# GpSimd joins the halves of the input norm's row statistics (one core, Mamba block with AdaLN)

## The chip, the cores and the metric

One core of one Trainium2 chip runs the whole program. The metric is the device time of one execution in microseconds, as a median of several executions. The profile is of one other execution, so its own time stands beside the median below.

## The reference, cut to what matters

The input is `x`, 4 batches of 1024 tokens with 256 features. The part that the change touches is the double layer norm ahead of the first projection:

```python
h = _layernorm(x, axis=-1) * (1 + ca) + sa          # AdaLN, per batch
# inside the attention-like block:
h = _layer_norm(h, norm_w, norm_b)
xr = h @ in_proj_w                                  # 256 -> 2 * 512
xs = silu(conv(xr[..., :512])); res = xr[..., 512:]
delta = softplus(...);  y = selective_scan(xs, delta, A, B, C, D)
x = x + ga * ((y * silu(res)) @ out_proj_w + residual)
# then a second AdaLN, a router over 8 experts, and one expert's two-layer network per batch
```

Each norm needs a mean and a variance over the 256 features of every token. The selective scan is a recurrence over the tokens with 16 states per channel, 512 channels.

## The kernel before, in words

The tokens are cut into 8 sections of 512 tokens (`NSEC`, numbered S or k from 0). A section's scan has 16 slots, one per state, so there are 128 slots (`i`). A slot has four positions (`p`), one per 128 channels; a section has 64 positions.

In each slot GpSimd makes `h = du * B` as two `product` calls of 128x1024 (L564), ahead of VectorE; ScalarE makes exp(delta * A) into PSUM (L678); VectorE runs four scans (L944) over them in place; TensorE transposes `h` (L1162) and VectorE adds `C * h` into `y` in three tiles (L954). The fourth token tile goes another way: GpSimd multiplies it into `z` (L573, `scale_tile`) and TensorE turns and sums it (L1170). `h` has three buffers (`HB`), so GpSimd can be at most about two slots ahead. The scan of slot 14 at p = 2 needs the second product of slot 14; TensorE's `turn_z(12)` comes ahead of the transposes of slot 13 in its order and needs GpSimd's `z` of slot 12.

All other work is put between these by hand. `PRE_POS` gives each preparation step of section k a position, counted from the start of section k - 1; a negative number lies in section k - 2. Every engine walks through the same positions and issues its part in that order, and the engines meet only at semaphores. For k = 2 to 7 the steps that matter here are:

- `ln1`, `ln1b` (positions 25, 26 of section k - 2): VectorE takes `bn_stats` (L928) of four tiles of 128 tokens, two and two. One `bn_stats` of 256 values leaves six numbers, two triples (count, mean, squared deviations) for the two halves of the row. Then, after a wait on the last of them, `bn_aggr` (L933) joins the halves into mean and variance, once for each tile: four instructions.
- `ln1_rs` (position 28): GpSimd adds eps (L580) and takes the power -0.5 (L582), on 128x4 values.
- `ln2a`, `ln2b` (position 33): VectorE normalizes and modulates: four `scalar_tensor_tensor` at L996 and four at L1002.
- `ln2s`, `ln2sb` (position 44): `bn_stats` and `bn_aggr` of the result, for the second norm.
- `ln2_rs` (position 47): GpSimd makes scale and bias of the second norm (L588, L589, L591, L593).
- `hn` (position 58): ScalarE applies them (L715).

In section k - 1 GpSimd also has, for the section k, `delta0`, `du0`, `delta1`, `du1` at positions 45, 47, 51 and 53 (L606, L610, 128x1024 each). So in sections 1 to 5 the `ln2_rs` of one section and the `delta`/`du` of the next lie close together on GpSimd. Section 0 has its steps ahead of the loop (`HEAD_POS`), section 1 has its norms there too (`FIRST_POS`). In even sections from 2 on VectorE also picks the expert in small steps (`select`, L1086 to L1107).

The second AdaLN (`x1`, `st_a`, `mv_a`) uses the same helper `stats` with other tiles and is left as it is.

Of the kernel before, what the change touches and what calls it, by code (L numbers as in the profile page):

```python
# [8 lines left out]
ALU = mybir.AluOpType  # L9
# [3 lines left out]
P = 128  # L13
NB, L, D = 4, 1024, 256
# [6 lines left out]
JT = TL // P  # L21
# [102 lines left out]
def build(nc, x, norm_w, norm_b, in_proj_w, conv_w, conv_b, x_proj_w, dt_proj_w, dt_proj_b, A_log, D_param,  # L124
          out_proj_w, Wp1, bp1, Wp2, bp2, W1, b1, W2, b2, Wo, bo, c, wmod, out):
    ctx = ExitStack()
    with ctx:
        def sb(name, shape, dt=F32):
            return ctx.enter_context(nc.sbuf_tensor(name, shape, dt))

        def sem(name):
            return ctx.enter_context(nc.semaphore(name))
# [61 lines left out]
        sres = sb("sres", [P, 2, KI, TL])  # L194
        st_p = sb("st_p", [P, JT, 6])
        mv_p = sb("mv_p", [P, JT, 2])
        rs_p = sb("rs_p", [P, 4, JT])


        yg_c = sb("yg_c", [P, KI, CH])  # L200
# [14 lines left out]
                      for n in ("pA", "pH", "pp")]  # L215
# [17 lines left out]

        s_x, s_prow, s_pch, s_pst, s_prs, s_hm, s_hn = (sem("s_x"), sem("s_prow"), sem("s_pch"), sem("s_pst"),
                                                        sem("s_prs"), sem("s_hm"), sem("s_hn"))
        s_nrm, s_yl, s_hl = sem("s_nrm"), sem("s_yl"), sem("s_hl")
        s_hxm, s_hx, s_hxd, s_move, s_pp, s_ppf = (sem("s_hxm"), sem("s_hx"), sem("s_hxd"), sem("s_move"), sem("s_pp"),
                                                   sem("s_ppf"))
# [299 lines left out]
        def _(gp):  # L538
# [35 lines left out]
                                 c_bc[:, j // 2 % 2, j % 2:j % 2 + 1, :].to_broadcast((P, KI, P)), ALU.mult).then_inc(s_z, 1)  # L574

            def pre(step, k):
                if step == "ln1_rs":
                    wait(gp, s_hn, 2 * k)
                    gp.wait_ge(s_pst, 2 * k + 1)
                    gp.tensor_tensor(rs_p[:, 0, :], mv_p[:, :, 1], eps_c[:, :], ALU.add).then_inc(s_prs, 1)  # L580
                    gp.wait_ge(s_prs, 2 * k + 1)
                    gp.tensor_tensor(rs_p[:, 1, :], rs_p[:, 0, :], mhalf[:, :], ALU.pow).then_inc(s_prs, 1)  # L582
                if step == "ln2_rs":

                    gp.wait_ge(s_pst, 2 * k + 2)
                    gp.wait_ge(s_prs, 2 * k + 2)
                    wait(gp, s_nrm, 4 * k)
                    gp.tensor_tensor(rs_p[:, 0, :], mv_p[:, :, 1], eps_c[:, :], ALU.add).then_inc(s_nrm, 1)  # L588
                    gp.tensor_tensor(rs_p[:, 2, :], zero_c[:, :], mv_p[:, :, 0], ALU.subtract).then_inc(s_nrm, 1)  # L589
                    gp.wait_ge(s_nrm, 4 * k + 1)  # L590
                    gp.tensor_tensor(rs_p[:, 1, :], rs_p[:, 0, :], mhalf[:, :], ALU.pow).then_inc(s_nrm, 1)  # L591
                    gp.wait_ge(s_nrm, 4 * k + 3)
                    gp.tensor_tensor(rs_p[:, 3, :], rs_p[:, 2, :], rs_p[:, 1, :], ALU.mult).then_inc(s_nrm, 1)  # L593
# [313 lines left out]
        def _(dve):  # L907
# [16 lines left out]
            def stats(src, st, mv, s_chain, chain, s_done, second):  # L924

                n = st.shape[1]
                for j in range(n // 2, n) if second else range(n // 2):
                    last = nc.vector.bn_stats(st[:, j, :], src[:, j, :])  # L928
                if second:
                    last.then_inc(s_chain, 1)  # L930
                    dve.wait_ge(s_chain, chain)
                    for j in range(n):
                        last = nc.vector.bn_aggr(mv[:, j, :], st[:, j, :])  # L933
                    last.then_inc(s_done, 1)
# [49 lines left out]
            def pre(step, k):  # L984
# [12 lines left out]
                                                              pre_row[:, 0:D], ALU.subtract, ALU.mult)  # L997
                    last.then_inc(s_pch, 1)
                if step == "ln2b":
                    dve.wait_ge(s_pch, 3 * k + 2)  # L1000
                    for j in range(JT):
                        last = nc.vector.scalar_tensor_tensor(hm_of(k)[:, j, :], hm_of(k)[:, j, :], rs_p[:, 1, j:j + 1],  # L1002
                                                              pre_row[:, D:2 * D], ALU.mult, ALU.add)
                    last.then_inc(s_hm, 1)
# [450 lines left out]
```

## Time and profile before

| | us |
|---|---|
| median of 3 executions | 1167.92 |
| lowest, highest | 1166.26, 1174.42 |
| the profiled execution | 1172.57 |
| its span, first to last instruction | 1170.8 |
| VectorE busy | 1014.8 (87%) |
| GpSimd busy | 924.7 (79%) |
| TensorE matmuls busy | 930.1 (79%) |
| ScalarE busy | 718.7 (61%) |

The busy shares are averages over a head of some 60 us, eight sections, and a tail of some 60 us. VectorE is the fullest engine, but three others are close, and each engine runs in a fixed order: what one microsecond on an engine costs depends on which engine is late at that place. In the rows PE is TensorE, DVE is VectorE, ACT is ScalarE, POOL is GpSimd.

### The profile page before, as it was taken

How to read it: one execution, taken by the hardware profiler on the slowest of the kernel's cores; microseconds unless marked ns; L12 is line 12 of the kernel's file. 1: busy time of each engine (PE TensorE's matmuls, PEld its weight loads, DVE VectorE, ACT ScalarE, POOL GpSimd, SP SyncE). 2: the span in 40 equal slices, each digit the busy share in tenths (PEclk: the TensorE clock that was granted, in tenths of full speed). 3: DMA queues.
4: the chain of work that ended last, by engine and by line, in shares of the span. 5: the costliest groups of instructions: out<-in, count | busy, mean ns of one | idle time of the engine just before them, and what ended most of it. 6: DMA issues, size and time to landing. Idle time of an engine off the chain costs nothing.

```text
span 1170.8 us, 13994 instructions
## 1 busy us (share of the span) xinstructions
PE 930.1 (79%) x4280; PEld 628.8 (54%) x4280; DVE 1014.8 (87%) x1306; ACT 718.7 (61%) x1161; POOL 924.7 (79%) x578
## 2 busy tenths in 40 slices
PE   4978667778688887978888897978888897667778
PEld 1344345435364466636665475636665475555666
DVE  3788989999999899999989999999989799989710
ACT  1464685557546876568666876568666866456342
POOL 5189799979998798869988798879988798769200
PEclk9988887988879898989899898989899898978889
DMA  5023211310153213221143202321133212311011
GB/s 152 9 80 95 81 46 46 117 46 24 45 163 104 83 37 104 90 72 47 55 131 121 84 32 100 99 73 41 56 117 108 83 55 86 126 72 36 1 45 36
DMA packets 64827, 87.79 MB, mean 75 GB/s; under 512 B 15722, under 2 KB 52590, under 8 KB 63726
## 3 DMA queue, kind: packets, MB, share of 16 engines
q1 hardware_dynamic: 61570, 86.89, 23.1%
q8 instruction: 35, 0.57, 0.2%
q10 hardware_dynamic: 3184, 0.02, 0.2%
q14 instruction: 38, 0.31, 0.1%
HBM read 70.80 MB, written 16.09 MB: 74 GB/s over the span
## 4 chain that ended last, share of the span: by engine, by line
PE 42%; DVE 18%; issue 17%; ACT 12%; POOL 9%; ACTq 1%; DMA 0%; DVEq 0%; POOLq 0%; SPq 0%
PE pH L1162 7%; DVE h L944 7%; DVE y L954 6%; PE pp L1235 5%; PE pp L1266 5%; POOL h L564 4%; PE pq L1332 4%; PE pq L1319 3%; PE pq L1374 2%; PE pY L1170 2%; ACT pA L678 2%; PE pp L1248 2%; PE pA L1319 1%; ACT L671 1%; POOL z L573 1%
## 5 line engine op out<-in xcount | busy, mean ns | idle before, releaser
L564 POOL TENSOR_TENSOR h<-du,b_bc 128x1024 f32<-128x1024 f32 x256 | 602.8, 2364 | 81.5 <-PE pH L1162 43.9
L678 ACT ACTIVATE pA<-delta,A_c 128x512 f32<-128x512 f32 x512 | 350.7, 692 | 201.1 <-DVE h L944 200.1
L1162 PE MATMUL pH<-ident,h 128*128 128x128 f32 x1536 | 258.4, 297 | 115.8 <-DVE y L954 79.4
L944 DVE TENSOR_TENSOR_SCAN h<-pA,carry,h 128x512 f32<-128x512 f32 x256 | 322.0, 1273 | 12.2 <-ACT pA L678 11.6
L944 DVE TENSOR_TENSOR_SCAN h<-pA,h 128x512 f32<-128x512 f32 x256 | 307.3, 1213 | 27.5 <-ACT pA L678 25.6
L954 DVE SCALAR_TENSOR_TENSOR y<-pH,C_t,y 128x512 f32<-128x512 f32 x384 | 281.2, 732 | 29.4 <-PE pH L1162 28.6
L1162 PEld LDWEIGHTS pH<-ident,h 128*128 128x128 f32 x1536 | 193.7, 152 | 205.4 <-DVE y L954 110.3
L573 POOL TENSOR_TENSOR z<-h,c_bc 128x512 f32<-128x512 f32 x128 | 163.0, 1273 | 47.8 <-DVE h L944 47.8
L1235 PE MATMUL pp<-hnT,w_in 128*128 128x512 f32 x248 | 124.6, 613 | 7.6 <-ACT hnT L725 4.1
L1248 PE MATMUL pp<-xpre,diag_w 128*128 128x512 f32 x224 | 108.5, 594 | 0.0
L1170 PEld LDWEIGHTS pY<-ident,z 128*128 128x128 f32 x512 | 69.2, 153 | 50.1 <-issue 28.1
L1170 PE MATMUL pY<-ident,z 128*128 128x128 f32 x512 | 85.6, 294 | 12.5 <-POOL z L573 12.5
L1266 PE MATMUL pp<-xs,w_x 128*128 128x512 f32 (+1 forms) x120 | 71.6, 741 | 20.6 <-ACT xs L768 20.6
L1319 PE MATMUL pq<-h2T,w 128*128 128x256 f32 x192 | 58.2, 432 | 9.1 <-ACT h2T L860 3.8
L1332 PE MATMUL pq<-g,w 128*128 128x256 f32 x192 | 59.4, 449 | 3.7 <-ACT g L832 3.7
L1235 PEld LDWEIGHTS pp<-hnT,w_in 128*128 128x128 f32 x248 | 42.5, 197 | 32.0 <-issue 22.1
L1266 PEld LDWEIGHTS pp<-xs,w_x 128*128 128x128 f32 (+1 forms) x120 | 22.4, 204 | 55.7 <-issue 53.9
L1319 PEld LDWEIGHTS pq<-h2T,w 128*128 128x128 f32 x192 | 38.0, 215 | 21.3 <-ACT h2T L860 7.3
L1374 PE MATMUL pq<-w_out,yg_c 128*128 128x256 f32 x176 | 45.5, 386 | 3.7 <-DVE x L1071 3.7
L1248 PEld LDWEIGHTS pp<-xpre,diag_w 128*128 128x128 f32 x224 | 37.3, 190 | 20.0 <-issue 19.7
L1332 PEld LDWEIGHTS pq<-g,w 128*128 128x128 f32 x192 | 39.8, 224 | 14.0 <-ACT g L832 9.0
L743 ACT COPY sres<-pp 128x512 f32<-128x512 f32 x32 | 18.7, 585 | 44.4 <-PE pp L1235 44.3
(214 smaller groups left out, 1192.1 us busy)
## 6 DMA issues: line engine op xcount, KB each, us to landing
b_bc<-brow_d SPq DMA_DIRECT2D x64, 512.0 KB, 3.7
c_bc<-crow_d SPq DMA_DIRECT2D x64, 128.0 KB, 4.0
yg_d<-yg_s SPq DMA_DIRECT2D x7, 1024.0 KB, 4.2
yg_c<-yg_d SPq DMA_DIRECT2D x12, 512.0 KB, 5.6
w<-in_L_ffn_W SPq DMA_DIRECT2D x8, 512.0 KB, 4.0
x_t<-in_L_attn_x SPq DMA_DIRECT2D x7, 512.0 KB, 4.3
hx_d<-x_t SPq DMA_DIRECT2D x7, 512.0 KB, 2.9
hx_c<-hx_d SPq DMA_DIRECT2D x12, 256.0 KB, 5.5
```

What stands on the lines that cost most here:

```text
L564: gp.tensor_tensor(h[:, i % HB, two, :], du[:, S % 2, two, :], b_bc[:, i // 2 % 2, i % 2:i % 2 + 1, :].to_broadcast((P, 2, TL)), ALU.mult) ...
L573: gp.tensor_tensor(z[:, j % ZB, :, :], h[:, j % HB, :, LA * P:], c_bc[:, j // 2 % 2, j % 2:j % 2 + 1, :].to_broadcast((P, KI, P)), ALU.mul ...
L678: nc.scalar.activation(exp_place(i, dt), delta[:, S % 2, dt, :], ACT.Exp, scale=A_c[:, dt, n:n + 1]).then_inc(s_dA, 1)
L944: nc.vector.tensor_tensor_scan(h[:, i % HB, dt, :], exp_place(i, dt), h[:, i % HB, dt, :], first, ALU.mult, ALU.add).then_inc(s_scan, 1)
L954: nc.vector.scalar_tensor_tensor(y[:, S % 2, lt, :], pH[(NV * j + lt) % 2][:, :], C_t[:, S % 2, lt, n:n + 1], y[:, S % 2, lt, :], ALU.mult ...
L1162: last = nc.tensor.transpose(pH[(NV * j + lt) % 2][:, dt * P:(dt + 1) * P], h[:, j % HB, dt, lt * P:(lt + 1) * P], ident[:, :])
L1170: last = nc.tensor.matmul(pY[:, dt * P:(dt + 1) * P], z[:, j % ZB, dt, :], ident[:, :], start=False, stop=(j % NS == NS - 1), is_transpose ...
L1235: last = nc.tensor.matmul(bank_of(k, name)[:, :], w_in[:, kd, part + kk * P:part + (kk + 1) * P], hnT[:, kd, :], start=(kd == 0), stop=(kd ...
L1248: last = nc.tensor.matmul(bank_of(k, name)[:, :], diag_w[:, kk, tap, :], xpre[:, kk, tap:tap + TL], start=(tap == 0), stop=(tap == KC - 1))
L1266: last = nc.tensor.matmul(bank_of(k, name)[0:rows, :], w_x[:, kk, cols], xs[:, kk, :], start=(kk == 0), stop=(kk == KI - 1))
L1319: last = nc.tensor.matmul(bk(step[:3])[:, (kk % 2) * CH:(kk % 2 + 1) * CH], w_1[:, kd, kk * P:(kk + 1) * P], w.h2T[:, kd, :], start=(kd == ...
L1332: last = nc.tensor.matmul(bk("down")[:, kd * CH:(kd + 1) * CH], w_2[:, kk, kd * P:(kd + 1) * P], w.g[:, kk, :], start=(kk == 0), stop=(kk ...
```

## The change

For the input norms alone (`mv_p`), VectorE stops after `bn_stats`; the wait on the last one and the four `bn_aggr` of each half are gone, which is eight instructions for each section. GpSimd does the join at the start of `ln1_rs` and of `ln2_rs`, for all four tiles at once on 128x4 values, with eight instructions: mean = (m1 + m2) / 2, variance = (q1 + q2 + (m1 - m2)^2 * D / 4) / D. Five are `tensor_tensor`, three are `tensor_scalar` with a constant. Five of the eight are a chain, each with a semaphore wait on the one before. `rs_p` grows by four rows, and there are two new semaphores. VectorE's wait in `ln2b` counts less, since its own chain semaphore is now raised once per section.

```diff
-        rs_p = sb("rs_p", [P, 4, JT])
+        rs_p = sb("rs_p", [P, 8, JT])
...
             def pre(step, k):
+                if step in ("ln1_rs", "ln2_rs"):
+
+                    u = int(step[2]) - 1
+                    m = 7 * (2 * k + u)
+                    wait(gp, s_hn, 2 * k)
+                    gp.wait_ge(s_pst, 2 * k + u + 1)
+                    if u:
+                        gp.wait_ge(s_hm, k + 1)
+                    gp.tensor_tensor(rs_p[:, 4, :], st_p[:, :, 1], st_p[:, :, 4], ALU.subtract).then_inc(s_agg, 1)
+                    gp.tensor_tensor(rs_p[:, 5, :], st_p[:, :, 1], st_p[:, :, 4], ALU.add).then_inc(s_agg, 1)
+                    gp.tensor_tensor(rs_p[:, 6, :], st_p[:, :, 2], st_p[:, :, 5], ALU.add).then_inc(s_agg, 1)
+                    gp.wait_ge(s_agg, m + 1)
+                    gp.tensor_tensor(rs_p[:, 7, :], rs_p[:, 4, :], rs_p[:, 4, :], ALU.mult).then_inc(s_agg, 1)
+                    gp.wait_ge(s_agg, m + 2)
+                    gp.tensor_scalar(mv_p[:, :, 0], rs_p[:, 5, :], 0.5, None, ALU.mult).then_inc(s_agg, 1)
+                    gp.wait_ge(s_agg, m + 4)
+                    gp.tensor_scalar(rs_p[:, 7, :], rs_p[:, 7, :], D / 4.0, None, ALU.mult).then_inc(s_agg, 1)
+                    gp.wait_ge(s_agg, m + 6)
+                    gp.tensor_tensor(rs_p[:, 6, :], rs_p[:, 6, :], rs_p[:, 7, :], ALU.add).then_inc(s_agg, 1)
+                    gp.wait_ge(s_agg, m + 7)
+                    gp.tensor_scalar(mv_p[:, :, 1], rs_p[:, 6, :], 1.0 / D, None, ALU.mult).then_inc(s_ag2, 1)
+                    gp.wait_ge(s_ag2, 2 * k + u + 1)
                 if step == "ln1_rs":
-                    wait(gp, s_hn, 2 * k)
-                    gp.wait_ge(s_pst, 2 * k + 1)
                     gp.tensor_tensor(rs_p[:, 0, :], mv_p[:, :, 1], eps_c[:, :], ALU.add).then_inc(s_prs, 1)
...
                 if step == "ln2_rs":
-                    gp.wait_ge(s_pst, 2 * k + 2)
...
-                if second:
+                if second and mv is mv_p:
+                    last.then_inc(s_done, 1)
+                elif second:
                     last.then_inc(s_chain, 1)
...
                 if step == "ln2b":
-                    dve.wait_ge(s_pch, 3 * k + 2)
+                    dve.wait_ge(s_pch, k + 1)
```

## Rows read from the trace of the kernel before

**Rows 1.** The page's busy time by engine: us, share of span, instructions
```profile
PE 930.1 (79%) x4280; PEld 628.8 (54%) x4280; DVE 1014.8 (87%) x1306; ACT 718.7 (61%) x1161; POOL 924.7 (79%) x578
```

**Rows 2.** Who waited for whom: us in total, times, longest
```profile
DVE h L944 <- ACT pA L678: 37.2, 47, 3.1
DVE y L954 <- PE pH L1162: 28.6, 48, 3.1
DVE h L944 <- POOL h L564: 2.3, 6, 0.6
```

**Rows 3.** Timeline of VectorE at ln1b, section 1: start us, us, instruction
```profile
241.40 0.75 DVE L928 BATCH_NORM_STATS2 st_p<-x_t 128x6 f32<-128x256 f32 x2
242.19 0.38 DVE L933 BATCH_NORM_AGGREGATE mv_p<-st_p 128x2 f32<-128x6 f32 x4
242.48 1.25 DVE L944 TENSOR_TENSOR_SCAN h<-pA,carry,h 128x512 f32<-128x512 f32 x1
```

**Rows 4.** Timeline of GpSimd, section 3, slots 10 to 15; [idle before <-releaser]
```profile
534.00 2.36 POOL L564 TENSOR_TENSOR h<-du,b_bc 128x1024 f32<-128x1024 f32 x1 [1.67 <-PE pH L1162]
...
544.49 0.20 POOL L588 TENSOR_TENSOR rs_p<-mv_p,eps_c 128x4 f32<-128x4 f32 x1
...
544.79 1.01 POOL L591 TENSOR_TENSOR rs_p<-rs_p,mhalf 128x4 f32<-128x4 f32 x1
545.88 0.20 POOL L593 TENSOR_TENSOR rs_p<-rs_p 128x4 f32<-128x4 f32 x1
546.03 2.37 POOL L564 TENSOR_TENSOR h<-du,b_bc 128x1024 f32<-128x1024 f32 x1
...
558.87 1.30 POOL L573 TENSOR_TENSOR z<-h,c_bc 128x512 f32<-128x512 f32 x1
560.10 2.39 POOL L564 TENSOR_TENSOR h<-du,b_bc 128x1024 f32<-128x1024 f32 x1
```

**Rows 5.** Groups of GpSimd by line: the nearest tensor_scalar; busy us, mean ns
```profile
L648 POOL TENSOR_SCALAR diag_D<-ident,D_c 128x128 f32<-128x128 f32 x4 | 2.3, 602 | 0.0
```

**Rows 6.** Chain that ended last, in the head: start us, us, what
```profile
21.08 0.39 DVE mv_p L933 x4
...
21.55 0.20 POOL rs_p L588
...
23.71 1.58 ACT hn L715 x3
```

**Rows 7.** Timeline of VectorE at ln2a, sections 1 and 2
```profile
253.98 5.31 DVE L996 SCALAR_TENSOR_TENSOR hm<-x_t,mv_p,pre_row 128x256 f32<-128x256 f32 x4
...
380.27 1.65 DVE L996 SCALAR_TENSOR_TENSOR hm<-x_t,mv_p,pre_row 128x256 f32<-128x256 f32 x4
```

**Rows 8.** Timeline of GpSimd from ln1_rs to ln2a, section 1
```profile
242.71 0.20 POOL L580 TENSOR_TENSOR rs_p<-mv_p,eps_c 128x4 f32<-128x4 f32 x1 [3.29 <-DVE mv_p L933]
...
253.37 4.84 POOL L564 TENSOR_TENSOR h<-du,b_bc 128x1024 f32<-128x1024 f32 x2
264.10 1.27 POOL L573 TENSOR_TENSOR z<-h,c_bc 128x512 f32<-128x512 f32 x1 [5.89 <-DVE h L944]
```

**Rows 9.** Timeline of VectorE around slot 14, sections 0, 1 and 3
```profile
183.39 1.22 DVE L944 TENSOR_TENSOR_SCAN h<-pA,h 128x512 f32<-128x512 f32 x1
...
304.07 1.28 DVE L944 TENSOR_TENSOR_SCAN h<-pA,carry,h 128x512 f32<-128x512 f32 x1 [0.48 <-POOL h L564]
...
562.76 1.27 DVE L944 TENSOR_TENSOR_SCAN h<-pA,carry,h 128x512 f32<-128x512 f32 x1
565.11 0.75 DVE L954 SCALAR_TENSOR_TENSOR y<-pH,C_t,y 128x512 f32<-128x512 f32 x1 [1.08 <-PE pH L1162]
```

**Rows 10.** Timeline of GpSimd, the second product of slot 14, sections 0 and 1
```profile
179.61 2.36 POOL L564 TENSOR_TENSOR h<-du,b_bc 128x1024 f32<-128x1024 f32 x1
...
301.62 4.68 POOL L564 TENSOR_TENSOR h<-du,b_bc 128x1024 f32<-128x1024 f32 x2
```

**Rows 11.** Timeline of TensorE, section 3, at the turn of z
```profile
561.01 0.60 PE L1170 MATMUL pY<-ident,z 128*128 128x128 f32 x4
```

More of the change, by code:

```diff
@@ L235, in build @@
                                                         sem("s_prs"), sem("s_hm"), sem("s_hn"))
+        s_agg, s_ag2 = sem("s_agg"), sem("s_ag2")
         s_nrm, s_yl, s_hl = sem("s_nrm"), sem("s_yl"), sem("s_hl")
```

## The prediction

> **What bounds the kernel.** I read the busy times first [rows 1]: VectorE 1014.8 us of a span of 1170.8, GpSimd 924.7. That gives an order and no answer. The waits come next [rows 2]: VectorE waits for ScalarE (37.2 us) and TensorE (28.6 us), and hardly for GpSimd: 2.3 us in 6 waits, none over 0.6. The tempting reading is that VectorE bounds and that GpSimd has room. The timelines say where that is so. Ahead of `ln1_rs` GpSimd stands 3.29 us waiting for the statistics, and after `ln2a` it waits 5.89 us for a scan [rows 8]: between slots 6 and 9 it has room. In slots 10 to 14 it has none: in section 3, after a wait of 1.67 us for a buffer at 534.00, it runs without a gap through `delta`, `du`, the four small `ln2_rs` instructions and the products [rows 4], and the product that the scan of slot 14 (p = 2) needs ends at 560.10 + 2.39 = 562.49, 0.27 us before that scan starts at 562.76 [rows 4, 9]. In section 1 that scan did wait, 0.48 us [rows 9]. I count five sections, 1 to 5, of this pattern; these two are its largest and its smallest margin. In section 0 the product ends at 181.97 and the scan starts at 183.39: 1.4 us of room [rows 9, 10].
>
> **What goes from VectorE.** The last `bn_stats` pair ends at 241.40 + 0.75 = 242.15, the joins start at 242.19, and the scan starts at 242.48, while a next instruction can start about 0.09 before the end of the one ahead (242.19 + 0.38 - 242.48) [rows 3]. Without the joins the scan could start at 242.06. So a half gives 0.42 us back, not four times the duration of a join. Twelve halves in the loop are 5.0 us; the four in the head are dealt with below.
>
> **What comes to GpSimd.** Eight instructions on 128x4. Of `tensor_tensor` the trace has this size: 0.20 us each, two started in 0.30 (544.49 to 544.79), and 0.08 between the end of one and the start of one that waits for it (544.79 + 1.01 to 545.88) [rows 4]. In steps: three independent ones, the fourth starts at 0.45 and ends at 0.65; the mean's scaling starts at 0.60; the squared difference's scaling follows at 0.75 and ends at 0.95; the add runs 1.03 to 1.23; the last scaling 1.31 to 1.51; eps can be added at 1.59. So a half adds 1.59 us if a `tensor_scalar` costs what a `tensor_tensor` costs. The trace has no `tensor_scalar` of this size. The nearest is 602 ns for 128x128 [rows 5]; with 0.60 three times (0.60 to 1.20, 1.15 to 1.75, 2.11 to 2.71) a half adds 2.79 us. The lower bound: not below the chain of five at 0.09 between starts, 0.5 us, as if the pipeline hid all. I take 1.59, as the size is the same as that of the `tensor_tensor` rows and 128x128 is 32 times as much, and keep both ends. The Trainium skill (GPSIMD Engine Reference, 4.1 Engine selection) says that VectorE is the engine for elementwise work, with GpSimd about twice as slow for two inputs and roughly at line rate for one. By that a `tensor_scalar` would be no dearer than a `tensor_tensor` and the half would stay at 1.59; by the row it could be 2.79, and no row here settles it.
>
> **The head.** Section 0's second norm lies on the chain: joins at 21.08, `ln2_rs` at 21.55, `hn` on ScalarE, then TensorE [rows 6]. Statistics end at 21.05, GpSimd would start at 21.14 (the wait between join's end and GpSimd was 0.08), and adds eps at 22.73 in place of 21.55: +1.2 us, all on the path. The first norms there wait for other inputs and I cost them at nothing; if that cover were gone it would be 1.1 each. Section 1's norms run later behind GpSimd's diagonal tiles; VectorE's work there is 1.6 later once more, and I take the cover to be TensorE's projections and convolutions.
>
> **The first half (`ln1_rs`) in sections 0 to 5.** Its 1.59 us fit into GpSimd's waits, so a reading by slack would cost them at nothing. But GpSimd's position against VectorE moves: it starts 0.45 earlier than before and is 1.1 us later than before afterwards (3.29 becomes 2.8). Now `ln2a`: four L996 took 1.65 us in section 2 but 5.31 in section 1, beginning at 253.98 while GpSimd ran two products from 253.37 to 258.21 [rows 7, 8]. They finish only as GpSimd stops: one got in at the end of each product. Uncontended one costs 1.65 / 4 = 0.41. Before, two were left when the products ended; they ended at 259.29 = 258.21 + 0.26 + 2 x 0.41. After, VectorE comes at 253.6 and the products end at 259.3; there is room for three, so one is left, and the four end at 259.3 + 0.26 + 0.41 = 260.0: 0.7 later than before, not 0.4 earlier. I book +0.7 for the odd sections 1, 3 and 5; 0 for 2 and 4, where L996 ran while GpSimd waited and will now meet it for one product, against one less collision in the expert's selection; -0.4 for section 0, where TensorE is late next anyway. Sum +1.7. The Trainium skill (SBUF — State Buffer, SBUF: two separate sides) states the mechanism: VectorE's instructions with two SBUF inputs and GpSimd's share a port pair, whoever starts first holds it for the whole instruction, and the other fully blocks. The trace agrees (5.31 against 1.65). Without this blocking, which the rows show whatever its name, these three sections would give 0.4 each and the forecast would be 3.3 us lower.
>
> **The second half (`ln2_rs`) in sections 0 to 5.** Here the 1.59 us go into the run without a gap [rows 4]. Everything behind it on GpSimd is later by that: `du` and `delta`, then the z of slot 12, then the product of slot 14. VectorE's scan waits for it, and so does TensorE, whose turn of z at 561.01 had 0.84 us of room after z's end at 560.17 and stands ahead of the transposes that VectorE's next adds wait for [rows 4, 11]. That next add already waited 1.08 us for TensorE [rows 9]; TensorE now comes 1.59 - 0.84 = 0.75 later, the scan 1.59 - 0.27 - 1.08 = 0.24 later than it could use. So section 3 pays 0.8. Section 1 has no room: 1.6. For 2, 4 and 5, between these two, I take 1.3, 0.8 and 1.0. Section 0 pays 1.6 - 1.4 = 0.2. Sum +5.7. VectorE's 0.42 from the joins is in none of these, since it then waits for GpSimd.
>
> **Sum.** 1.2 + 1.7 + 5.7 = +8.6 us. The span goes from 1170.8 to 1179.4; the profiled execution's 1172.57 would be 1181.2. The median of the runs, 1167.92, stands 4.65 below that execution, so the forecast of the median is 1167.92 + 8.6 = 1176.5, rounded to 1176.
>
> **Rivals.**
> (a) GpSimd's work is hidden, VectorE's saving reaches the end: -5.0 + 1.2 = -3.8, 1164. For it: 2.3 us of waits for GpSimd in all [rows 2]. Against: margins of 0 to 0.3 us in five sections [rows 9]. It decides where GpSimd's join costs less than 0.3 us a half. 12 in 100.
> (b) The stalls fall together with waits on TensorE and ScalarE that are there anyway (65.8 us [rows 2]), and only the head's 1.2 and some 1 to 2 us stay: 1170. 20 in 100.
> (c) `tensor_scalar` costs near 0.6: 1.2 more a half, on the head and on nine of the twelve halves (six second ones, three first ones): +12, 1188. It decides at about 0.35 us for one. 16 in 100.
> (d) My forecast, own range 1171 to 1183: 50 in 100. The rest, 2 in 100, is anything else, such as a shift that removes L996's collisions.
>
> **How the numbers follow.** A change of under 1% (11.7 us) can hardly be told from none. Slower by over 1% means above 1179.6: all of (c) and the upper third of (d), 0.32. Faster by over 1% would need more than twice what the joins cost in all: 0.01. Within 1%: 0.67. The range 1167 to 1188 leaves out (a) and what lies beyond (c).
>
> **What would show it.** Right: the eight instructions take 1.5 to 1.7 us a half; VectorE's waits for GpSimd's products rise from 2.3 us to some 6 to 9; the scan of slot 14, p = 2 waits in sections 1 to 5; L996's four take 6 us or more in the odd sections; `hn` in the head starts 1.2 us later. Wrong: small instructions of 0.4 us or more; margins of slot 14 that stay positive; L996 no longer than before, which would mean that GpSimd's position against VectorE did not move.

## The result and the profile after

| | before | after |
|---|---|---|
| median of 4 executions each, us | 1170.35 | 1183.78 |
| lowest, highest | 1166.26, 1174.42 | 1182.47, 1185.36 |
| the profiled execution | 1172.57 | 1183.61 |
| its span | 1170.8 | 1181.5 |

The change makes the kernel slower: the medians differ by 13.4 us, the ratio is 1.012, 95% interval 1.009 to 1.015. Within the profiled executions the span grew by 10.7 us. The median of before is over four executions here, one more than ahead of the prediction.

The page's busy times, in the form of [rows 1]:

```profile
PE 933.7 (79%) x4280; PEld 630.9 (53%) x4280; DVE 1015.3 (86%) x1242; ACT 718.8 (61%) x1161; POOL 951.2 (81%) x706
```

VectorE has 64 instructions fewer and is busy 0.5 us longer than before. GpSimd has 128 more and is busy 26.5 us longer. The groups of VectorE show where the joins' time went (shapes kept apart; busy us, mean ns, idle before). After:

```profile
L1018 DVE SCALAR_TENSOR_TENSOR hm<-x_t,mv_p,pre_row 128x256 f32<-128x256 f32 x28 | 40.5, 1504 | 0.0
L1024 DVE SCALAR_TENSOR_TENSOR hm<-hm,rs_p,pre_row 128x256 f32<-128x256 f32 x28 | 11.8, 483 | 0.2
```

Before:

```profile
L996 DVE SCALAR_TENSOR_TENSOR hm<-x_t,mv_p,pre_row 128x256 f32<-128x256 f32 x28 | 26.7, 1011 | 0.0
L1002 DVE SCALAR_TENSOR_TENSOR hm<-hm,rs_p,pre_row 128x256 f32<-128x256 f32 x28 | 15.8, 626 | 0.2
```

L1018 is the old L996 and L1024 the old L1002, with the same 28 instructions on the same data. Together they went from 42.5 to 52.3 us: +9.8 us of VectorE's time, with nothing added to them.

The waits (us in total, times, longest), as in [rows 2]; L966 is the old L944, L976 the old L954, L698 the old L678, L1184 the old L1162, L565 the old L564:

```profile
DVE h L966 <- ACT pA L698: 37.5, 45, 3.1
DVE y L976 <- PE pH L1184: 32.3, 48, 3.0
DVE h L966 <- POOL h L565: 6.1, 8, 3.0
PE pY L1192 <- POOL z L574: 20.8, 16, 5.1
```

VectorE's own waits for GpSimd grow by 3.8 us only. TensorE's for GpSimd's `z` grow by more: 8 of them, 12.5 us in all, became 16 of 20.8, and VectorE's for TensorE follow (28.6 to 32.3).

**Where in the sections.** I took the start of each scan of VectorE in both traces and subtracted. This is my own subtraction of start times, in us later than before; "7.2" is slot 7, p = 2:

```
section  slot 0  slot 6   7.2   slot 9  13.2   15.2
0         1.90    0.71    0.32   2.41   0.05   1.65
1         1.65    1.66    1.26   2.78   2.39   6.74
2         6.74    4.64    4.33   5.26   4.89   6.01
3         6.02    6.99    6.59   8.13   8.13   9.09
4         9.09    8.24    8.24   8.84   8.38   9.75
5         9.75    7.88    7.49   9.01   8.86  10.08
6        10.08   10.70   10.69  10.69  10.77  10.77
7        10.77   10.71   10.72  10.72  10.80  10.80
end      10.67
```

A row is read from left to right. From slot 6 to 7.2 the joins of `ln1b` are gone (-0.4). From 7.2 to slot 9 there is a step up: `ln2a`. From 13.2 to 15.2 there is another: slot 14. Both are in sections 0 to 5 and neither in 6 and 7, which prepare no section. What is given back lies at the start of sections 2, 4 and 5.

**The first step: L1018.** GpSimd after, section 1 (timeline; start us, us, instruction), to be held against [rows 8]:

```profile
243.95 0.20 POOL L586 TENSOR_TENSOR rs_p<-st_p 128x4 f32<-128x4 f32 x1 [2.46 <-DVE st_p L948]
...
245.67 0.20 POOL L601 TENSOR_TENSOR rs_p<-mv_p,eps_c 128x4 f32<-128x4 f32 x1
...
256.34 5.05 POOL L565 TENSOR_TENSOR h<-du,b_bc 128x1024 f32<-128x1024 f32 x2
```

VectorE after, the same stretch, against [rows 7]:

```profile
255.23 6.83 DVE L1018 SCALAR_TENSOR_TENSOR hm<-x_t,mv_p,pre_row 128x256 f32<-128x256 f32 x4
262.10 1.67 DVE L1024 SCALAR_TENSOR_TENSOR hm<-hm,rs_p,pre_row 128x256 f32<-128x256 f32 x4
```

The join takes 245.67 - 243.95 = 1.72 us. It begins in a wait that shrinks from 3.29 to 2.46, and yet it is paid for: the two products now end at 256.34 + 5.05 = 261.39, and the four L1018 end at 262.06. That is 0.26 + 0.41 after the products, so one instruction was left where before there were two. Their time went from 5.31 to 6.83, +1.52, which is the step in the table (1.26 to 2.78).

**The second step: slot 14.** TensorE after, section 1:

```profile
306.27 1.11 PE L1192 MATMUL pY<-ident,z 128*128 128x128 f32 x4 [5.07 <-POOL z L574]
307.17 1.06 PE L1184 MATMUL pH<-ident,h 128*128 128x128 f32 x4
308.03 3.23 PE L1257 MATMUL pp<-hnT,w_in 128*128 128x512 f32 x4
311.10 1.04 PE L1184 MATMUL pH<-ident,h 128*128 128x128 f32 x8
311.97 1.88 PE L1257 MATMUL pp<-hnT,w_in 128*128 128x512 f32 x4
```

TensorE before, the same work:

```profile
301.71 0.66 PE L1170 MATMUL pY<-ident,z 128*128 128x128 f32 x4 [3.21 <-POOL z L573]
302.20 0.60 PE L1162 MATMUL pH<-ident,h 128*128 128x128 f32 x4
302.64 1.88 PE L1235 MATMUL pp<-hnT,w_in 128*128 128x512 f32 x4
304.36 1.04 PE L1162 MATMUL pH<-ident,h 128*128 128x128 f32 x8
305.23 1.88 PE L1235 MATMUL pp<-hnT,w_in 128*128 128x512 f32 x4
```

Two things add up. The turn of z starts 4.56 us later, of which 2.39 was there before the slot: 2.17. That is near the join's 1.72 and the 0.4 by which VectorE now runs earlier against GpSimd; this split is my reading. And from there to the last row TensorE takes 5.70 us instead of 3.52: 2.18. The sum is 4.35, which is the table's 2.39 to 6.74. The windows say why the same matmuls take longer (us; busy us of PE, PEld, DVE, ACT, POOL with instructions; granted clock; DMA share; GB/s). After:

```profile
306.00:310.00 4.00, 3.73 (x11) 2.70 (x12) 1.73 (x2) 0.00 (x0) 4.00 (x3) 0.50 0.01 2
310.00:314.00 4.00, 4.00 (x17) 2.19 (x17) 1.48 (x3) 2.70 (x5) 4.00 (x3) 0.91 0.00 0
```

Before:

```profile
302.00:306.00 4.00, 4.00 (x22) 2.61 (x21) 2.79 (x4) 1.44 (x3) 4.00 (x2) 1.00 0.00 0
```

In the window behind its wait of 5.07 us TensorE was granted 0.50, the 1.2 GHz level; before, behind 3.21 us, it had 1.00, the 2.4 GHz level. In section 3 there is no such fall. VectorE after, section 3, shows the plain form of the step, against [rows 9]:

```profile
571.18 0.75 DVE L976 SCALAR_TENSOR_TENSOR y<-pH,C_t,y 128x512 f32<-128x512 f32 x1 [1.25 <-PE pH L1184]
572.41 1.28 DVE L966 TENSOR_TENSOR_SCAN h<-pA,carry,h 128x512 f32<-128x512 f32 x1 [0.47 <-POOL h L565]
574.20 0.75 DVE L976 SCALAR_TENSOR_TENSOR y<-pH,C_t,y 128x512 f32<-128x512 f32 x1 [0.51 <-PE pH L1184]
```

**What comes back.** At the start of section 2, TensorE before had a slow stretch of its own; these rows, with the window around the last, are from the kernel before:

```profile
333.59 0.67 PE L1225 MATMUL pp<-ident,hn 128*128 128x128 f32 x4 [2.98 <-issue]
...
336.93 2.05 PE L1235 MATMUL pp<-hnT,w_in 128*128 128x512 f32 x2 [0.96 <-ACT hnT L725]
```

```profile
336.00:338.00 2.00, 1.07 (x2) 0.59 (x3) 2.00 (x3) 1.47 (x3) 2.00 (x2) 0.50 0.39 156
```

and this one from the changed kernel, the same two matmuls:

```profile
343.20 1.10 PE L1257 MATMUL pp<-hnT,w_in 128*128 128x512 f32 x2 [1.37 <-ACT hnT L745]
```

The later kernel does not have it (granted clock 1.00 from 342 to 344), and the table falls from 6.74 to 4.64. So of the 4.35 lost in section 1 some 2.1 returns at once: the fall of the clock has moved from one place to another. The returns of sections 4 and 5 I did not look into. The length of the wait alone does not say whether the clock falls. Behind the 2.98 us at 333.59 it was 0.51 (334 to 336). In `e3_none`, a kernel described below, it was 1.00 (335 to 337) behind an equal wait at the same place:

```profile
335.28 0.63 PE L1228 MATMUL pp<-ident,hn 128*128 128x128 f32 x4 [2.98 <-issue]
```

### The profile page after: what moved, and what is told of

It is laid out like the page before. It is cut to its first block, busy times and chain, and to the rows that moved or that the text cites. A ratio compares the mean times of both kernels' runs of the same rounds, so it can differ in the third digit from the quotient of the medians.

```text
span 1181.5 us, 14066 instructions
## 1 busy us (share of the span) xinstructions
PE 933.7 (79%) x4280; PEld 630.9 (53%) x4280; DVE 1015.3 (86%) x1242; ACT 718.8 (61%) x1161; POOL 951.2 (81%) x706
## 4 chain that ended last, share of the span: by engine, by line
PE 35%; issue 17%; POOL 17%; DVE 17%; ACT 9%; DMA 3%; DVEq 0%; ACTq 0%; POOLq 0%; SPq 0%
POOL h L565 7%; DVE h L966 7%; PE pH L1184 6%; DVE y L976 5%; PE pq L1341 4%; PE pp L1257 4%; PE pp L1288 3%; PE pq L1354 3%; DVE hm L1018 3%; POOL z L574 3%; PE pp L1270 2%; POOL du L630 2%; POOL delta L626 2%; PE pY L1192 2%; ACT pA L698 2%
## 5 line engine op out<-in xcount | busy, mean ns | idle before, releaser
L565 POOL TENSOR_TENSOR h<-du,b_bc 128x1024 f32<-128x1024 f32 x256 | 604.0, 2369 | 65.6 <-PE pH L1184 35.4
L698 ACT ACTIVATE pA<-delta,A_c 128x512 f32<-128x512 f32 x512 | 350.4, 691 | 207.5 <-DVE h L966 206.4
L1184 PE MATMUL pH<-ident,h 128*128 128x128 f32 x1536 | 256.1, 296 | 112.5 <-DVE y L976 74.3
L966 DVE TENSOR_TENSOR_SCAN h<-pA,h 128x512 f32<-128x512 f32 x256 | 306.5, 1210 | 30.8 <-ACT pA L698 25.5
L966 DVE TENSOR_TENSOR_SCAN h<-pA,carry,h 128x512 f32<-128x512 f32 x256 | 321.2, 1270 | 13.2 <-ACT pA L698 12.1
L976 DVE SCALAR_TENSOR_TENSOR y<-pH,C_t,y 128x512 f32<-128x512 f32 x384 | 279.9, 729 | 33.3 <-PE pH L1184 32.3
L1184 PEld LDWEIGHTS pH<-ident,h 128*128 128x128 f32 x1536 | 193.7, 151 | 198.4 <-DVE y L976 102.7
L1192 PE MATMUL pY<-ident,z 128*128 128x128 f32 x512 | 87.0, 298 | 20.9 <-POOL z L574 20.8
L1288 PE MATMUL pp<-xs,w_x 128*128 128x512 f32 (+1 forms) x120 | 72.1, 745 | 20.8 <-ACT xs L788 20.8
```

The source lines that it names most:

```text
L565: gp.tensor_tensor(h[:, i % HB, two, :], du[:, S % 2, two, :], b_bc[:, i // 2 % 2, i % 2:i % 2 + 1, :].to_broadcast((P, 2, TL)), ALU.mult) ...
L698: nc.scalar.activation(exp_place(i, dt), delta[:, S % 2, dt, :], ACT.Exp, scale=A_c[:, dt, n:n + 1]).then_inc(s_dA, 1)
L966: nc.vector.tensor_tensor_scan(h[:, i % HB, dt, :], exp_place(i, dt), h[:, i % HB, dt, :], first, ALU.mult, ALU.add).then_inc(s_scan, 1)
L976: nc.vector.scalar_tensor_tensor(y[:, S % 2, lt, :], pH[(NV * j + lt) % 2][:, :], C_t[:, S % 2, lt, n:n + 1], y[:, S % 2, lt, :], ALU.mult ...
L1184: last = nc.tensor.transpose(pH[(NV * j + lt) % 2][:, dt * P:(dt + 1) * P], h[:, j % HB, dt, lt * P:(lt + 1) * P], ident[:, :])
L1192: last = nc.tensor.matmul(pY[:, dt * P:(dt + 1) * P], z[:, j % ZB, dt, :], ident[:, :], start=False, stop=(j % NS == NS - 1), is_transpose ...
```

## The experiments

Theory A goes on from the prediction: the loss is GpSimd's lateness, paid at two places, `ln2a` through the collision with L1018 and slot 14 through `z` and the second product. Against it stand, in turn, that the loss is VectorE's changed position, that one of the two places makes all of it, that the head makes a tenth of it, and that a better position of the steps would hide the join. Each kernel's shifts below are its scan starts less those of before, as in the table. They come from one execution each, and executions of the unchanged kernel lay between 1166.3 and 1176.8. So I read a step of a section only where it recurs in other kernels at the same place, and give the ratio to the kernel before beside it. "Span" is that of the profiled execution; before's is 1170.8.

### One half of the join at a time

`e1_first` keeps the join on GpSimd for the first norm alone, `e2_second` for the second alone (the counts of the semaphores follow and are left out here):

```diff
-                if step in ("ln1_rs", "ln2_rs"):
+                if step == "ln1_rs":        # e1_first;  e2_second: "ln2_rs"
```

> GpSimd joins the first norm's halves (ln1_rs) only; the second norm keeps bn_aggr on VectorE. Theory A (two places of loss: collisions of ln2a's two-input instructions with GpSimd's products after ln1_rs, and the late z and product of slot 14 after ln2_rs): each of sections 1 to 5 shows a step of +1.5 at slot 8 against the kernel before and none at slot 14; after the 0.4 saved a section nets +1.1 in odd and +0.6 in even sections, about +4 to +5 us in all, span near 1175. Theory B (the first half is hidden in GpSimd's 3.3 and 5.9 us waits): VectorE's 0.42 x 6 remains, -2.5 us, span near 1168.

> GpSimd joins the second norm's halves (ln2_rs) only. Theory A: the head's +1.2 to +1.9, no step at slot 8, and steps of +1 to +1.7 at slot 14 in sections 0 and 2 to 5, a larger one of some +4 in section 1, where TensorE waits long for z and its granted clock then falls; in all +5 to +9 us, span 1176 to 1180. Theory B (only the collisions at ln2a cost anything): +1.2 - 2.5, span near 1169.5.

| | span | against before | ratio (95%) |
|---|---|---|---|
| e1_first | 1175.9 | +5.1 | 1.0040 (1.0020 to 1.0059) |
| e2_second | 1182.8 | +12.0 | 1.0091 (1.0060 to 1.0122) |

The places are as A has them. In e1_first the steps at `ln2a` are there (section 1 from 0.15 to 1.65, section 3 from 0.54 to 2.06, section 5 from 2.50 to 4.01) and slot 14 shows at most 0.14. In e2_second nothing moves between 7.2 and slot 9, within 0.02 in all eight sections, and slot 14 steps by 1.6, 4.7, 1.1, 0.1, 1.0 and 1.2 in sections 0 to 5 (in section 3 another 1.2 comes just ahead of it). VectorE's group tells the same. e1_first:

```profile
L1019 DVE SCALAR_TENSOR_TENSOR hm<-x_t,mv_p,pre_row 128x256 f32<-128x256 f32 x28 | 39.8, 1479 | 0.0
```

e2_second:

```profile
L1020 DVE SCALAR_TENSOR_TENSOR hm<-x_t,mv_p,pre_row 128x256 f32<-128x256 f32 x28 | 26.8, 1012 | 0.0
```

So the longer L1018 is the first half's doing and nothing else's. The size of the second half was missed: 12.0 by the span and 10.7 by the ratio, where 5 to 9 was expected. By the spans the two do not add, 5.1 + 12.0 = 17.1 against 10.7 for both: in the whole change sections 2, 4 and 5 give 4.8 us back at their start, in e2_second section 2 gives 1.4 and section 4 hardly anything. By the ratios they do, within their intervals: 0.40% + 0.91% of 1171 is 15.3 us, against 13.8 for both. So the gap may belong to the single executions.

### No join at all

`e3_none` leaves the join out on both engines and takes the first of the two triples as it is, so its output is another one. It is VectorE's saving without GpSimd's price. The cut is against the kernel before:

```diff
-                    gp.tensor_tensor(rs_p[:, 0, :], mv_p[:, :, 1], eps_c[:, :], ALU.add).then_inc(s_prs, 1)
+                    gp.tensor_tensor(rs_p[:, 0, :], st_p[:, :, 2], eps_c[:, :], ALU.add).then_inc(s_prs, 1)
...                # and st_p for mv_p in ln2_rs and at L996; VectorE's bn_aggr are gone
```

> Nobody joins: scale and shift are taken from the first half row's three numbers, so the output is that of other statistics. VectorE is relieved as in the change, GpSimd has nothing added. Theory A: VectorE's saving of 0.42 for each of 12 halves in the loop and about 0.5 in the head reaches the end nearly whole, where VectorE is the late engine: -3.5 to -5.5 us, span 1165 to 1167. Theory C (TensorE and ScalarE set the pace, VectorE's time is worth nothing): span within 1 us of before.

Span 1164.1 (-6.7), ratio 0.9947 (0.9928 to 0.9966). The saving is real. The changed kernel has the same saving and GpSimd's join beside it, so its loss is that join's; the 6.7 is a little over what was expected. Section 1 is instructive: the shift goes from -1.36 to +1.69 at slot 14, though nothing was added. TensorE of e3_none there:

```profile
300.83 1.12 PE L1173 MATMUL pY<-ident,z 128*128 128x128 f32 x4 [3.69 <-POOL z L573]
...
302.59 3.62 PE L1238 MATMUL pp<-hnT,w_in 128*128 128x512 f32 x4
```

and its window:

```profile
300.00:304.00 4.00, 3.17 (x10) 2.44 (x11) 1.90 (x3) 0.28 (x1) 4.00 (x3) 0.50 0.00 0
```

TensorE waits 3.69 us for the same `z` instead of 3.21, and this time the clock behind the wait was 0.50. What was lost there came back by section 4.

### The join done twice

`e4_both` leaves VectorE its wait and its `bn_aggr`, into a tile that nobody reads, beside GpSimd's join:

```diff
+        mv_x = sb("mv_x", [P, JT, 2])
...
-                    stats(x_of(k), st_p, mv_p, s_pch, 3 * k + 1, s_pst, step == "ln1b")
+                    stats(x_of(k), st_p, mv_x, s_pch, 3 * k + 1, s_pst, step == "ln1b")
```

> Both join: GpSimd as in the change, and VectorE keeps its eight bn_aggr, into a tile that nobody reads. Theory A: in the second half VectorE waits for GpSimd anyway and its 0.42 is worth little, in the first half it is worth 0.4 for each of 6; span +2 to +5 over the change, 1184 to 1187. Theory D (costs add up, GpSimd's price is the change's loss plus VectorE's whole saving): +5.0 to +5.5 over the change, 1187.

Span 1186.7, ratio 1.0106 (1.0061 to 1.0150). That span is 5.2 over the changed kernel, which is what all of VectorE's 12 times 0.42 would give. But the medians, 1185.13 and 1183.78, differ by 1.4, and the profiled execution has a step of 2.1 us at slot 7 of section 7, where the change does nothing. e9_best and e12_dose have it too; its cause stays open. Between "the saving counts" and "the saving is lost in waits for GpSimd" this run decides nothing.

### GpSimd's second step eight positions later

`ln2_rs` moved from position 47 to 55, behind `delta` and `du`, with the change (`e5_late`) and without it (`e6_late_before`):

```diff
-... ln2s=-20, ln2sb=-20, ln2_rs=-17, hn=-6, ...
+... ln2s=-20, ln2sb=-20, ln2_rs=-9, hn=-6, ...
```

> The change, with GpSimd's whole ln2_rs (join and the four instructions of before) moved from position 47 to 55, behind the z of slot 12 and the second product of slot 14. Theory A (the second half's cost is that this z and this product come late, in section 1 with a fall of TensorE's clock behind it): the steps at slot 14 go, TensorE's wait of 5.07 us for z in section 1 shrinks to below 3, and some 8 to 11 us of the change's time go: span 1171 to 1174. Theory E (the added 1.9 us a half cost GpSimd's time wherever they stand): slot 15 or the next section shows the same step, span stays near 1181.

> The kernel before with the same move of ln2_rs to position 55, join still on VectorE. Theory A: only the old 1.45 us leave the tight stretch, so section 1 gains about 1.5 us, the others 0 to 0.5 as TensorE bounds them there: span -2 to -4, 1167 to 1169. Theory E: no change, 1170.8.

e5_late: span 1179.1, ratio 1.0088 (1.0056 to 1.0119). e6_late_before: 1166.5, ratio 0.9990 (0.9970 to 1.0009): its profiled execution is 4.3 us faster than that of before, its median 2.7 us, and the interval does not exclude no change. A's figure for e5 was missed by 5 us or more. The product of slot 14 is in time again, as A said: VectorE of e5_late waits for GpSimd's products 1.6 us in all instead of 6.1 (3.0 of those lie ahead of the very first scan). But from 13.2 to 15.2 it still costs 0.7, 1.1, 1.5, 0.8, 1.3 and 1.0. Waits of e5_late:

```profile
DVE h L966 <- ACT pA L698: 43.3, 49, 3.1
DVE h L966 <- POOL h L565: 1.6, 4, 0.6
ACT hn L735 <- POOL rs_p L613: 16.9, 5, 13.0
ACT g L868 <- POOL rs_a L656: 8.3, 4, 2.4
PE pY L1192 <- POOL z L574: 25.5, 18, 4.9
```

ScalarE in e5_late, section 1:

```profile
308.46 1.09 ACT L735 ACTIVATE hn<-hm,rs_p 128x256 f32<-128x256 f32 x2 [2.14 <-POOL rs_p L613]
```

Now `hn` waits for the late scale (13.0 us in the head, as before; 3.9 in sections 0, 1, 2 and 4), ScalarE runs exp behind it, and VectorE waits for ScalarE: 43.3 us, after 37.5. In sections 2 to 5 there is a second wait of the same kind. GpSimd makes the scale `rs_a` of the second AdaLN behind the late step, and ScalarE's `g` waits for it: 8.3 us, against 3.6 in the changed kernel and 1.2 before. In section 3 that is the only one of the two, 1.98 us at 576.80, and the scan of slot 15 then waits 0.77 for ScalarE. TensorE's waits for `z` did not go either: 25.5 us after 20.8, as behind the wait of section 1, now 2.08 us, come others of up to 3.71. The stall was moved, not removed.

### VectorE's `ln2a` one position later

`ln2a` and `ln2b` go from position 33 to 34, with the change (`e7_a34`) and without it (`e8_b34`). In the changed kernel that puts VectorE's four L1018 behind one more scan and one more add, so that they meet GpSimd's pair of products later in its course.

```diff
-... ln2a=-31, ln2b=-31, ln2s=-20, ...
+... ln2a=-30, ln2b=-30, ln2s=-20, ...
```

> The change, with VectorE's ln2a and ln2b one position later (34), so that they meet GpSimd 1.8 us nearer to the point where it stands waiting for VectorE's scan. Theory A (two-input instructions of VectorE end only between GpSimd's): one collision less in sections 1, 3 and 5, each gives back about 1.5 us at slot 8, some -4 to -6 us against the change, span 1175 to 1177. Theory F (ln2a is slow by itself, from data or memory): unchanged, 1181.

> The kernel before with ln2a and ln2b one position later. Theory A: one of the two collisions left in odd sections, -1.5 us each there, about -0.2 in even ones: -3 to -5 us, span 1166 to 1168. Theory F: unchanged, 1170.8.

VectorE of e7_a34, section 1:

```profile
256.39 5.21 DVE L1018 SCALAR_TENSOR_TENSOR hm<-x_t,mv_p,pre_row 128x256 f32<-128x256 f32 x4
```

5.21 instead of 6.83. From 7.2 to slot 9 the shifts now go +0.5, -0.1, -1.0, -0.1, -1.0 and -0.1 in sections 0 to 5, where the changed kernel had +2.1, +1.5, +0.9, +1.5, +0.6 and +1.5. The sum of those steps is -1.7 us here and 8.2 in the changed kernel. At the place A is right. At the end it is not: span 1180.9, only 0.6 below the changed kernel, ratio 1.0104 (1.0070 to 1.0138). The 9.9 us are lost again elsewhere. By engine they are waits of VectorE, for ScalarE 43.6 (37.5) and for TensorE 35.6 (32.3), 9.4 together. By place, the returns of sections 2 and 5 are gone (0.0 and +0.7 where there were -2.1 and -1.9), and other sections give the rest. These are two views of the same time and do not add. So the collisions of `ln2a` are shown at their place; that they set the end of the program is not.

e8_b34: span 1165.8, ratio 0.9957 (0.9936 to 0.9978), as large as expected. The collision is in the kernel before too, and one position takes 1.6 us of it out of each of sections 1, 3 and 5 by slot 9. But this is not where the 4.9 us of the span come from: by 13.2 the three sections have given 1.3, 1.7 and 1.3 of it back. Most of what stays arises in the head (1.1), at the starts of sections (1.8 net) and in sections 0, 2 and 4 (1.2 net), for reasons that stay open. The expectation was right in its number and only in part in its path.

### Both positions at once

> The kernel before with both moves: ln2a and ln2b at 34, ln2_rs at 55, the join still on VectorE. If the two places are independent, their gains add: -4.2 and -5.0, span 1161 to 1163, and it is faster than both kernels. If the gain at one place is given back at the other (as with ln2a at 34 in the change, which gained 8 us of steps at slot 8 and ended only 0.6 us earlier), span 1165 to 1167.

> The change with both moves. Theory G (the change loses by its places only; once both are moved, VectorE's 0.42 a half wins): at or below the kernel before with the same moves, 1160 to 1163. Theory A with a third place (the join's 1.9 us a half then makes the second norm's scale late for ScalarE's hn at position 58, behind which the exponentials stand): 8 to 12 us above the kernel before with both moves, span 1171 to 1175, with VectorE's waits for ScalarE at slots 14 and 15.

`e9_best` is the kernel before with `ln2a`, `ln2b` at 34 and `ln2_rs` at 55; `e10_change_best` is the changed kernel with the same.

| positions | before's join, span | GpSimd's join, span | difference | by the ratios, of 1171 |
|---|---|---|---|---|
| all as they were | 1170.8 | 1181.5 | +10.7 | 1.0118: 13.8 |
| ln2_rs at 55 | 1166.5 (e6) | 1179.1 (e5) | +12.6 | 1.0088 - 0.9990: 11.5 |
| ln2a, ln2b at 34 | 1165.8 (e8) | 1180.9 (e7) | +15.1 | 1.0104 - 0.9957: 17.2 |
| both | 1161.6 (e9) | 1173.9 (e10) | +12.3 | 1.0059 - 0.9946: 13.2 |

This is the main result. At none of these positions is the join hidden: e10 is 7.6 below the changed kernel, but the same positions give before 9.2. At each of four placements GpSimd's join costs 10.7 to 15.1 us by the spans and 11.5 to 17.2 by the ratios, and the intervals of the ratios, 3 to 5 us either way for a difference, leave no ground to rank the four. With both moves part of the cost is seen as ScalarE's wait for `rs_a`, and little as the expected one of `hn` (1.7 us outside the head, against 0.4 in e9_best). e10_change_best:

```profile
ACT g L868 <- POOL rs_a L656: 7.6, 4, 1.9
```

e9_best:

```profile
ACT g L848 <- POOL rs_a L636: 0.6, 2, 0.4
```

The rival that is left was not run: the steps that read GpSimd's results, `hn` and `g`, kept their positions in all four pairs, and so did `ln1_rs`. e9_best is faster than both kernels: median 1164.53 against 1171.47, ratio 0.9946 (0.9931 to 0.9961). As with e8, its 9.2 us do not come off at the moved steps: what `ln2a` gains by slot 9 (6.2) is given back by 13.2 (7.1), and the starts of sections gain 9.9 in sum; why is open. e10_change_best stays slower than before, 1.0059 (1.0037 to 1.0081).

### The head

`e11_head` leaves sections 0 and 1, whose norms lie in the head, with VectorE's joins:

```diff
+                if step in ("ln1_rs", "ln2_rs") and k >= 2:
```

> The change for sections 2 to 7 only; sections 0 and 1, whose norms lie in the head, keep bn_aggr on VectorE. Theory A: the scan starts at its old time (1.9 us earlier than in the change), but the slot-14 step of section 0 is a wait for GpSimd's own chain, so about 1.6 to 1.9 us stay gained: span 1179 to 1180. If the head's delay is taken up by later slack: within 0.5 of 1181.5.

The first scan starts 0.34 after before's instead of 1.90. The span is 1181.1: only 0.4 less than with the whole change, ratio 1.0094 (1.0077 to 1.0111). The rival of this expectation is right. The head's delay is real where it arises and mostly gone within section 0: against e11_head the changed kernel is 1.56 late at the first scan, 0.39 at slot 6 and 0.34 at the section's end.

### More of the same work

`e12_dose` adds twelve small `tensor_tensor` of 128x4 to `ln2_rs` of sections 2 to 7. From the first instruction of the join to the adding of eps it is then 3.51 us instead of 1.72 (1.9 more was expected): 1.79 each time, 10.7 us in six sections:

```diff
+                    if u and k >= 2:
+                        for e in range(12):
+                            gp.tensor_tensor(pad_p[:, e, :], eps_c[:, :], mhalf[:, :], ALU.add)
```

> The change plus twelve independent small instructions on GpSimd in ln2_rs of sections 2 to 7, 12 x 0.155 = 1.9 us more for each of six. Theory A (nothing hides GpSimd's time there any more): each of sections 0 to 5 pays the whole 1.9, +9 to +12 us over the change, span 1190 to 1193. Rival (the loss there is a fixed cost of the added waits and hand-overs): +0 to +3.

Span 1202.7: 21.2 over the changed kernel, but this profiled execution is the longest of four. The medians, 1201.78 and 1183.78, differ by 18.0, and by the ratio to before, 1.0245 (1.0221 to 1.0269) after 1.0118, it is 14.9 us, some 4 us either way. That the time is hidden is refuted. A's size, 9 to 12, was too low by the span and the medians; by the ratios it may hold. The steps from 13.2 to 15.2 are 5.1, 3.4, 4.5, 2.7, 4.3 and 3.0, sum 23.0 against 10.6: 12.4 for 10.7 added, a little over one for one; A says one for one. In the profiled execution the other 9 are mainly the 4.8 us of returns at the start of sections 2, 4 and 5, which are all gone (0.0, 0.0, +0.3), and the 2.1 us of section 7 that e4_both has as well. Waits of e12_dose, against those above:

```profile
DVE y L980 <- PE pH L1188: 46.5, 54, 3.1
DVE h L970 <- POOL h L566: 7.4, 11, 2.3
PE pY L1196 <- POOL z L575: 29.6, 15, 4.9
```

Even here VectorE hardly waits for GpSimd itself (7.4). It waits for TensorE (46.5 after 32.3), which waits for GpSimd.

## Why the prediction held, and which steps did not

The direction and the kind of loss held, the size was low. The forecast was +8.6 us. The profiled execution gave +10.7, the medians +13.4, and the interval of the ratio, of 1171, is 10.5 to 17.2: 8.6 lies below it.

The forecast of the median was 1176 and it came out at 1183.78, also because the three executions behind the 1167.92 were low: the fourth made it 1170.35, and beside the experiments the kernel before had medians of 1171.4 to 1171.8. The 1183.78 is inside the range of 1167 to 1188, by luck as much as by working: it is just above the forecast's own 1171 to 1183, which had 50 in 100, between that and the 1188 of rival (c), which the price of `tensor_scalar` refutes.

The median lies on the slower side of 1%, to which the prediction gave 0.32; the likeliest case, within 1%, did not come by the medians, though the interval of the ratio begins at 1.009. Rival (a), the work hidden, is refuted. (b), that the stalls coincide with others, does hold for part: for the head and for section 0.

- **GpSimd's price.** Forecast 1.59 a half, measured 1.72 (1.71 to 1.74 in fifteen halves; 3.18 in one, in the head). The open price came out at the low end. Groups of GpSimd, after:

```profile
L592 POOL TENSOR_SCALAR mv_p<-rs_p 128x4 f32<-128x4 f32 x16 | 4.2, 264 | 0.0
...
L598 POOL TENSOR_SCALAR mv_p<-rs_p 128x4 f32<-128x4 f32 x16 | 3.7, 230 | 1.4
...
L586 POOL TENSOR_TENSOR rs_p<-st_p 128x4 f32<-128x4 f32 x16 | 3.4, 215 | 15.9 <-DVE st_p L948 15.9
```

  A `tensor_scalar` takes 230 to 264 ns, a `tensor_tensor` 215. The Trainium skill (GPSIMD Engine Reference, 4.1 Engine selection) puts an operation with one input roughly at line rate and one with two at about half the speed of VectorE. The trace does not bear that order out at four values for each partition: the one-input form is slightly the dearer. A `tensor_tensor` of 1024 values took 2369 ns, 11 times as long as one of 4, so at this size nearly all of the time does not depend on the number of values.
- **VectorE's saving.** Forecast 0.42 a half; the table has 0.39 to 0.41 from slot 6 to 7.2 in sections 0, 1, 3 and 5. This step held.
- **The head, +1.2 "all on the path".** The size at the place held, the conclusion failed. The chain in the head, after:

```profile
20.87 0.17 POOL rs_p L586
...
22.57 0.20 POOL rs_p L608
...
24.74 1.58 ACT hn L735 x3
```

  Eps is added 1.02 later than at 21.55 and `hn` starts 1.03 later than at 23.71 [rows 6]. The first scan was 1.9 late; one transfer behind `hn` also came out longer (the broadcast into `b_bc` 5.50 us, 4.23 before). In the four other kernels with the same head (e5, e7, e10, e12) the first scan was 1.05 to 1.39 late, so the rest of the 1.9 is this execution's. But e11 shows what the head is worth at the end: 0.4. Section 0 had waits that took the rest up, which I had not looked for: the chain ahead of the loop is the path only as far as the next slack.
- **The first half, +1.7.** The mechanism was right: one L1018 left in place of two. That the collision comes from the first half and goes with the position is shown by e1, e2 and e7. The size was low. The odd sections gave 1.52 at the place and 1.12 net of the saving, where I had 1.1 and 0.7: 0.13 is the dearer join, and the products themselves stretched from 4.84 to 5.05. The even ones, booked at 0 because L996 met no product there, gave 0.6. With GpSimd 1.3 us later they do now: in section 2 the four take 5.20 us instead of 1.65. Of these 3.55 us, 2.0 are a collision that the first L1002 had before and no longer has, and 0.6 the smaller collisions in the expert's selection; 0.9 is left. Section 0, booked at -0.4, had +2.1 at the place, which was gone again by 13.2. The Trainium skill (SBUF — State Buffer, SBUF: two separate sides) has whoever starts first hold the shared port pair for the whole instruction. The trace agrees: in section 1 of the changed kernel single instructions of L1018 took from 472 to 2577 ns, by this row (ns: least, median, most):

```profile
L1018 DVE SCALAR_TENSOR_TENSOR hm<-x_t,mv_p,pre_row x4: 472/2008/2577, 255.2 to 261.6; 128x256 f32<-128x256 f32 x4
```

- **The second half, +5.7.** Sections 3, 4 and 5 held in kind: 1.0, 1.4 and 1.2 from 13.2 to 15.2, forecast 0.8, 0.8 and 1.0. Section 2 had 1.1, forecast 1.3. Two terms failed. Section 1 was booked at 1.6 as "no room" and cost 4.35, of which 2.18 is TensorE at 0.50 of its clock. I priced the wait of TensorE and not what a longer wait does to the work behind it. Section 0 was booked at 0.2 from a margin of 1.4 us, and cost 1.6: there GpSimd's product ended 2.16 late and not 1.59, which is 0.7 over the margin, and after it the scan of slot 14, p = 3, waits another 0.80 for ScalarE.
- **Not foreseen at all** are the returns: 2.1, 0.9 and 1.9 us at the start of sections 2, 4 and 5. Added up by the table: head 1.9; first half with its saving 6.3, less the 2.4 that section 0 takes up again; second half 10.6, less 1.4 between slot 9 and 13.2; starts of sections -4.5, with the +1.0 and +0.6 of sections 3 and 6 in it; together 10.5 of the 10.7. My terms had 1.2 + 1.7 + 5.7. The total came near that of the profiled execution by luck: terms that were too small by some 6 us met 4.5 us of returns that I had left out.
- **"VectorE's waits for GpSimd's products rise to 6 to 9".** They did, 6.1 us, but this was a poor sign: 3.0 of it is one wait. In the loop the loss shows as waits for TensorE and as a longer L1018, neither of which carries GpSimd's name. "The scan of slot 14 waits in sections 1 to 5" held in sections 2 to 5 (and in 0), 0.47 to 0.49 us each; in section 1 it was TensorE and ScalarE. "L996's four take 6 us or more" held: 6.83 in sections 1 and 5 and 6.84 in section 3.

What stays open: whether the two halves add; where the gains of the moved positions in the kernel before reach the end; the 2.1 us in section 7; and why the clock fell in one place and not in the other.

## What to carry to other kernels

Moving work from the fullest engine to one with more idle time pays only if the receiver is idle where the work lands, and if its position against its partners may move. Look at the gaps ahead of the next thing that somebody waits for, and at who runs beside the receiver afterwards: here 1.7 us that began in an idle stretch still cost 1.5, because two engines that block each other met for one instruction longer. A cost is best compared at several placements of the neighbouring steps; where it stays (10.7 to 15.1 us here), it most likely belongs to the change and not to its place.

## What the runs showed of the hardware

- The same matmuls after a wait of TensorE: 3.21 us was followed by a clock of 1.00, 3.69 us (e3_none) and 5.07 us (after) by 0.50. Four 128x512 matmuls behind the two longer waits took 3.62 and 3.23 us instead of 1.88. The length of the wait alone does not decide it: 2.98 us at one place was followed by 0.51 before and by 1.00 in e3_none.
- Eight small GpSimd instructions on four values for each partition take 1.72 us in a row; the four `bn_aggr` of VectorE that they replace had cost 0.4 with their wait, a factor of four.
- 10.7 us of added GpSimd time made the median 18.0 us longer (14.9 by the ratios, 21.2 by the profiled executions). At slot 14, where GpSimd has no gap, 12.4 us of it were paid in the profiled execution; whether the end is later by more than what was added is not settled.
- A `scalar_tensor_tensor` of 128x256 with both tensors in SBUF takes 0.47 us when GpSimd stands, and up to 2.58 us beside a GpSimd `tensor_tensor` of 128x1024.
